# A recommendation tower with table lookups by one-hot matmul: ScalarE makes part of the one-hots, and the first group's values are spread in two parts

## The edit

1. **One-hots on ScalarE.** For the first half of the batch, the c = 1 one-hot of tables 2, 4, 5 and 7, for the second half that of tables 1 to 8, are made by ScalarE, in two instructions: `|125 + p - low|` (Abs), a wait for it, then `relu(1 - that)`. VectorE makes only c = 0 there. The four of the first half stand ahead of `round_dense`; those of the second half stand behind `spread_group` (tables 1 and 2 in group 1, 6 and 7 in group 2), behind `copy_z` (3 and 4 in group 1, 8 in group 2) and behind the first `relu1` of group 2 (5). A `look_up` and the second load of the low digits wait for both engines' semaphores.
2. **Group 0 spread in two parts.** The copies that read none of the last two tables' values (all of chunks 0 to 3 and two vectors of chunk 4; 14 copies) start once seven tables are looked up and release the transposes of chunks 0 to 3 (`spread_ready`). Six copies for the other five vectors wait for all nine (`late_spread`) and are waited for by the transposes of chunk 4.
3. **`last_coef`** is made for four `k` after table 4, four after table 6 and eight after table 8, none after table 2.

```diff
+def reads_late(f):
+
+    return any(first_value(f) < (s + 1) * D and first_value(f) + J > s * D for s in ONE_HOT[-LATE:])
...
-def spread_runs():
+def spread_runs(chosen):
...
-            fs = list(range(lo + odd, hi, 2))
+            fs = [f for f in range(lo + odd, hi, 2) if chosen(f)]
             while fs:
                 n = 1
-                while n < len(fs) and first_value(fs[n]) == first_value(fs[0]) + 13 * n:
+                while n < len(fs) and fs[n] == fs[0] + 2 * n and first_value(fs[n]) == first_value(fs[0]) + 13 * n:
...
-RUNS = spread_runs()
+LATE = 2
+RUNS = spread_runs(lambda f: True)
+assert not any(reads_late(f) for f in range(FM))
+EARLY_RUNS, LATE_RUNS = spread_runs(lambda f: not reads_late(f)), spread_runs(reads_late)
...
-LAST_COEF_AT = (2, 4, 6, 8)
+LAST_COEF_AT = {4: 4, 6: 4, 8: 8}
+HOTS_BEHIND_RELU = {2: (5,)}
+HOTS_BEHIND_SPREAD = {1: (1, 2), 2: (6, 7)}
+HOTS_BEHIND_Z = {1: (3, 4), 2: (8,)}
...
+ACT_HOTS = ((2, 4, 5, 7), tuple(range(1, NSMALL)))
+
+
+def vector_hots(half, n):
+
+    return sum(2 - (m in ACT_HOTS[h]) for h in range(half + 1) for m in range(NSMALL if h < half else n + 1))
+
+
+def scalar_hots(half, n):
+
+    return sum(m in ACT_HOTS[h] for h in range(half + 1) for m in range(NSMALL if h < half else n + 1))
...
@@ load_low (SyncE) @@
-                    sp.wait_ge(onehot_ready, 2 * NSMALL)
+                    sp.wait_ge(onehot_ready, vector_hots(0, NSMALL - 1))
+                    if ACT_HOTS[0]:
+                        sp.wait_ge(act_onehot, scalar_hots(0, NSMALL - 1))
...
@@ ScalarE @@
+            def scalar_onehot(half, n):
+
+                act.wait_ge(low_in[n // 3], 16 * (half + 1))
+                if half > 0:
+                    act.wait_ge(onehot_used, NSMALL + n + 1)
+                act.activation(onehot[:, n, 1, :], low_h[0:RC, n, :], ACT.Abs, scale=-1.0,
+                               bias=low_sb[:, 1:2]).then_inc(distance_done, 1)
+                act.wait_ge(distance_done, scalar_hots(half, n))
+                act.activation(onehot[:, n, 1, :], onehot[:, n, 1, :], ACT.Relu, scale=-1.0,
+                               bias=one_sb).then_inc(act_onehot, 1)
...
+            def spread_group(g, p):
+                act.wait_ge(gathered[p], gathered_by(g))
+
+                if g == 0:
+                    act.wait_ge(looked_up, NSMALL - LATE)
+                    copy_runs(g, p, EARLY_RUNS).then_inc(spread_ready, 1)
+                act.wait_ge(looked_up, NSMALL * (g // 2 + 1))
+                if g == 0:
+                    copy_runs(g, p, LATE_RUNS).then_inc(late_spread, 1)
+                else:
+                    copy_runs(g, p, RUNS).then_inc(spread_ready, 1)
...
+            for n in ACT_HOTS[0]:
+                scalar_onehot(0, n)
             round_dense()
...
                             relu1(g - 1, i)
+                            if i == 0:
+                                for n in HOTS_BEHIND_RELU.get(g, ()):
+                                    scalar_onehot(1, n)
                 if g < GROUPS - 1:
                     spread_group(g + 1, 1 - p)
+                for n in HOTS_BEHIND_SPREAD.get(g, ()):
+                    scalar_onehot(1, n)
...
                 copy_z(g, p)
+                for n in HOTS_BEHIND_Z.get(g, ()):
+                    scalar_onehot(1, n)
...
@@ VectorE, make_onehot @@
-                for c in range(2):
+                for c in range(1 if n in ACT_HOTS[u // 2] else 2):
...
@@ TensorE, look_up, the loop over the nine tables, transpose_values @@
-                pe.wait_ge(onehot_ready, 2 * (u // 2 * NSMALL + n + 1))
+                pe.wait_ge(onehot_ready, vector_hots(u // 2, n))
+                if scalar_hots(u // 2, n) > 0:
+                    pe.wait_ge(act_onehot, scalar_hots(u // 2, n))
...
-                    for k in range(made, made + K // len(LAST_COEF_AT)):
+                    for k in range(made, made + LAST_COEF_AT[n]):
...
                 if i == 2:
+                    if g == 0:
+                        pe.wait_ge(late_spread, 1)
                     pe.wait_ge(product_ready, NC * g + 2)
```

More of the change, by code:

```diff
@@ L132, in shape_constants @@
     high_digit = np.broadcast_to(np.arange(DMAX), (P, DMAX))
-    return slot_mask, np.concatenate([slot_block, half, low_digit, high_digit], 1).astype(np.float32)
+    one = np.ones((P, 1))
+    return slot_mask, np.concatenate([slot_block, half, low_digit, high_digit, one], 1).astype(np.float32)
 def dlrm_tower(nc, ids, ids_d, small_tables, tables, x0_m, x0_l, dense_t, alpha, w_hv, w1z, w1d, w2, b2, w3,
@@ L393, in round_dense, with copy_runs @@
                 act.activation(w1d_sb[:, :], w1d_f, ACT.Copy).then_inc(dense_high, 1)
-            def spread_group(g, p):
-                act.wait_ge(gathered[p], gathered_by(g))
-                act.wait_ge(looked_up, NSMALL * (g // 2 + 1))
+            def copy_runs(g, p, runs):
                 last = None
-                for f0, count, i0, width in RUNS:
+                for f0, count, i0, width in runs:
                     for odd in range(2):
@@ L409, in spread_group @@
                         last = act.activation(dst, src, ACT.Copy)
-                last.then_inc(spread_ready, 1)
+                return last
+            def spread_group(g, p):
[8 more added lines that the diff above has]
+                    copy_runs(g, p, RUNS).then_inc(spread_ready, 1)
             def window(g, i0, count, width):
```

8 lines of the change are left out of this document (6 added, 2 removed).

## The program it belongs to

```python
e = jnp.stack([tbl_0[ids[:, 0]], ..., tbl_15[ids[:, 15]]], axis=1)
A = jnp.repeat(x0, s, axis=1)
Bm = jnp.repeat(xl, f, axis=2).reshape(b, s * f, d)
z = jnp.einsum('bnh,bnd,nk,khd,kd->bkh', A, Bm, alpha, w, hv[..., 0])
h = jnp.concatenate([z.reshape(z.shape[0], -1), dense_ctx], axis=1)
h = jnp.maximum(h @ W_top1 + b_top1, 0.0)
h = jnp.maximum(h @ W_top2 + b_top2, 0.0)
y = h @ W_top3
```

## Where the time went without the edit

| | |
|---|---|
| three runs | 196.53, 197.52, 198.72 us (median 197.52) |
| the profiled execution, its own time | 195.42 us |
| its span, first to last instruction | 193.6 us |
| TensorE matmul / weight loads busy | 164.8 us (85%) / 123.2 us (64%) |
| VectorE busy | 148.5 us (77%), 171 instructions |
| ScalarE busy | 65.8 us (34%), 211 instructions |
| GpSimd busy | 110.4 us (57%), of it 109.0 us in 112 gathers |
| DMA | 26.63 MB, mean 138 GB/s |

### Its profile

How to read it: one execution, slowest core, us unless ns; L and a number is a source line. 1 busy time by engine, 2 the same in 40 slices (tenths; PEclk the granted TensorE clock), 3 DMA queues, 4 the chain that set the end, 5 groups by cost and what they waited for, 6 DMA issues and landing times.

```text
span 193.6 us, 5077 instructions
## 1 busy us (share of the span) xinstructions
PE 164.8 (85%) x2170; PEld 123.2 (64%) x2170; DVE 148.5 (77%) x171; ACT 65.8 (34%) x211; POOL 110.4 (57%) x119
## 2 busy tenths in 40 slices
PE   0456996368969998998979999999999899899992
PEld 0445996336757676676757777867667566575681
DVE  3697699788999989999898779687993993795000
ACT  3693051902411353134111811271136227311322
POOL 4788777777777877777777777777773000000000
PEclk9999999657999999999999999999999999999999
DMA  5689999993299969501990099109918920000000
GB/s 117 203 294 349 261 222 224 232 246 84 70 330 251 237 167 204 153 10 11 222 219 13 9 206 224 31 7 214 231 14 172 218 54 0 3 0 0 3 0 2
DMA packets 16402, 26.63 MB, mean 138 GB/s; under 512 B 4060, under 2 KB 6620, under 8 KB 16252
## 3 DMA queue, kind: packets, MB, share of 16 engines
q1 hardware_dynamic: 12460, 25.22, 53.3%
q0 software_dynamic: 3632, 1.06, 4.5%
q10 hardware_dynamic: 288, 0.04, 0.1%
HBM read 26.26 MB, written 0.05 MB: 136 GB/s over the span
## 4 chain that ended last, share of the span: by engine, by line
PE 60%; DVE 25%; issue 7%; DMA 3%; ACT 3%; SPq 1%; DVEq 0%; ACTq 0%
PE bank L679 16%; PE bank L700 14%; DVE prod L586 14%; PE bank L710 11%; PE bank L635 11%; DVE onehot L531 4%; PE bank L669 3%; DVE picked L543 3%; PE bank L694 3%; DMA prod<-small_tables 3%; ACT spread L409 2%; DVE prod L503 1%; DVE parts L507 1%; PE bank L618 1%; DVE e_all L547 1%
## 5 line engine op out<-in xcount | busy, mean ns | idle before, releaser
L338 POOL DMA_INDIRECT e_all<-tbl,ids_sb x112 | 109.0, 973 | 35.3 <-issue 33.8
L586 DVE TENSOR_TENSOR prod<-x_main,bank 128x2048 f32<-128x2048 f32 x32 | 72.2, 2279 | 8.7 <-issue 7.5
L679 PE MATMUL bank<-prod,coef 128*32 128x256 f32 x640 | 44.1, 394 | 8.6 <-DVE prod L586 8.5
L635 PE MATMUL bank<-parts,onehot 125*128 125x80 bf16 (+1 forms) x864 | 38.7, 209 | 4.1 <-DVE onehot L531 4.0
L635 PEld LDWEIGHTS bank<-parts,onehot 125*128 125x128 bf16 x864 | 36.6, 106 | 8.0 <-issue 3.4
L409 ACT ACTIVATE spread<-e_all 128x128 f32<-128x128 f32 (+3 forms) x128 | 28.9, 328 | 14.6 <-DMA e_all<-tbl,ids_sb 8.8
L679 PEld LDWEIGHTS bank<-prod,coef 128*32 128x32 f32 x640 | 17.1, 111 | 22.8 <-DVE prod L586 9.0
L710 PE MATMUL bank<-h_sb,w_sb 128*128 128x256 f32 x128 | 31.5, 390 | 0.0
L700 PE MATMUL bank<-z_sb,w1z_sb 128*128 128x256 f32 x128 | 30.3, 379 | 0.0
L710 PEld LDWEIGHTS bank<-h_sb,w_sb 128*128 128x128 f32 x128 | 23.2, 189 | 8.3 <-issue 4.1
L419 ACT ACTIVATE h_sb<-bank 128x512 f32<-128x512 f32 x16 | 9.6, 597 | 52.7 <-PE bank L700 52.7
(11 more groups left out here) (41 smaller groups left out, 59.8 us busy)
## 6 DMA issues: line engine op xcount, KB each, us to landing
x_main<-x_m SPq DMA_DIRECT2D x16, 512.0 KB
x_last<-x_l SPq DMA_DIRECT2D x32, 256.0 KB
low_h<-low_dram SPq DMA_DIRECT2D x6, 768.0 KB, 8.4
e_all<-tbl,ids_sb POOLq DMA_INDIRECT x112
x_last<-dense_t SPq DMA_DIRECT2D x1, 1024.0 KB, 10.6
prod<-small_tables SPq DMA_DIRECT2D x1, 672.0 KB, 5.4
w1z_sb<-w1z SPq DMA_DIRECT2D x1, 512.0 KB, 18.5
w_sb<-w SPq DMA_DIRECT2D x1, 512.0 KB, 16.8
```

The costliest lines, as they stand in the source:

```text
L338: pool.indirect_dma_start(out=e_all[:, t * E + s * D:t * E + (s + 1) * D], out_offset=None, in_=tables[s], in_offset=bass.IndirectOffsetOn ...
L586: dve.tensor_tensor(prod[:, c, :, :], x0[:, p, :, :], value_bank(g, c // 2)[:, c % 2 * GB:(c % 2 + 1) * GB].unsqueeze(1).broadcast_to([P, ...
L635: last = pe.matmul(look_ps[i % 2][:, t * w:(t + 1) * w], onehot[:, n, c, at:at + P], parts[:, part, col:col + w], start=(t == 0 and c == 0 ...
L679: last = pe.matmul(z_ps[p][32 * q:32 * q + 32, a * GB:(a + 1) * GB], coef[:, c, 4 * a + q, :], prod[:, c, 4 * a + q, :], start=(c == 0 and ...
```

## Forecast, written ahead of the run

It took VectorE to bound up to 38 us, then mostly TensorE, with GpSimd's gathers a third stream. Terms 2.9 (start) and 1.1 (groups 1 and 2) summed to 4.0 us, 2.0% less: median 193.5 us, range 191.0 to 196.8.

## Measured

The kernel now needs 0.78% less time.

| | before | changed |
|---|---|---|
| median, 20 runs each | 196.31 us (194.53 to 198.72) | 195.05 us (193.16 to 196.49) |
| ratio | | 0.9922, 95% interval 0.9899 to 0.9945 |
| a second group of runs | 196.14 us | 194.02 us, ratio 0.9907 (0.987 to 0.9945) |
| profiled execution: own time, span | 195.42, 193.6 us | 195.55, 193.7 us |
| VectorE / ScalarE busy | 148.5 / 65.8 us | 144.1 / 92.2 us |

The time lies in the stated range (191.0 to 196.8) and the sign is right, but the gain is 1.5 us by the ratio, not 4.0. That is less than 1%, the case to which the prediction gave 0.15. Executions more than 1.5% above the fastest of their kernel are left out of the ratios. The profiled execution shows no gain at all, and that will turn out to be the most useful thing about it.

A forecast was written before the change was run, and what follows sets the result against it.

The forecast's parts named there:

- The third stream, GpSimd: GpSimd's gathers: one lands up to 5.7 us after its issue, and no step on other engines makes it earlier.
- The price of a pair: Two one-hots on ScalarE, four activations of 1024 columns: 2.3 us, bounds 2.0 and 3.75 us.
- ScalarE late: Rival: pairs dearer than 2.5 us delay the contraction at 77.4; at 3.6 us a pair, +3 us, 200.5; chance 0.07.
- The start, term 2.9 us: Group 0's start: first product at 35.2 instead of 38.12 us, 2.9 us earlier.
- The walk: Step-by-step forecast of the start's lookups, picks and one-hots from 17.17 us to the first product at 35.2.
- Lookup 8 to 30.3: Start: the lookup of table 8 ends at 30.3 us, its pick at 31.35, against 33.07 before.
- with the 5.7 us of the 28th it lands at 29.3: Start: the 14th gather, issued by 23.59, lands at 29.3 us; bounds 23.6 and 33.15.
- The gathers cap this gain at 2.9 us: Group 1's spread still begins at 47.13 on its gathers, so 1.6 us more from a faster clock would be lost.
- Groups 1 and 2, term 1.1 us: Eight one-hots fewer on VectorE count at three places on the chain; gain 1.1 us.
- ends at 58.9 and with 5.7 lands at 64.6: Group 2: the 42nd gather's issue ends at 58.9, it lands at 64.6; ScalarE's work behind up to 0.9 us late.
- The gathers come late: Rival: 14th gather lands at 31 to 33, group 2 as late; gain 1.9 to 3.6, middle 2.7 us, 194.8; chance 0.13.
- TensorE stays slow longer: Rival: the slow pace of the first lookups lasts to 27 us; gain 2.8 us, 194.7; chance 0.13.

The follow-up runs named there:

- relief: Both remedies kernel, with x0 and last-chunk loads also held for group 0's gathers, dense weights and group 1's last chunk for group 1's: ratio 0.9816, median 192.82 us.

## Afterwards

### Why the prediction was right in sign and too large

- **What bounds the kernel.** Right for the start; and that VectorE counted in three later places. The third stream, GpSimd, I named and then used as a cap at one place only, group 1. It was the cap at group 2 that mattered.
- **The price of a pair**: 2.3 us forecast, 2.22 measured. ScalarE was not late by its own work, and "ScalarE late" did not happen.
- **The start, term 2.9 us: measured 1.5** (first product 36.61 for 35.2). The walk has picks 5 to 7 within 0.1 us (and picks 3 and 4 by 0.7 too early). Two steps failed. "Lookup 8 to 30.3" failed: a halt in TensorE's instruction stream started it at 30.67 in the profile, where the walk has 29.3, and between 30.4 and 31.1 in six of the others. I had not seen it in the trace of before, and it is hardly to be seen there: the weight loads of lookup 7 stop for 0.11 us after the 17th of 24 and go on at 29.99. By the 16 records above, the place is 8 records ahead of lookup 8 in that kernel, that is after the 16th; TensorE came to it late and lost next to nothing. And "with the 5.7 us of the 28th it lands at 29.3" was mis-sized: 7.3 us, at 31.2. The second alone would have cost little: where it was removed (relief), the first product moved by 0.8 us only, since split_dense stands behind lookup 8.
- **"The gathers cap this gain at 2.9 us"**: right as a mechanism (transposes of group 1 waited 0.15 us for a spread that began at 47.32), but with 1.5 gained it had only that to cap. Moving it to 42.76 gained nothing.
- **Groups 1 and 2, term 1.1 us: measured a loss of 1.6 us in one profile, a gain of 0.9 in another.** The saving on VectorE was real (waits for products 3.1 to 1.5). The step that failed is "ends at 58.9 and with 5.7 lands at 64.6": the issue ended at 59.9 and 59.05, and the landing took 8.5 and 7.3 us, so that the data came 3.8 and 1.7 us late. I had counted 0.2 of 0.44 us lost for it. With two pairs (4.4 us) behind the spread, what is late beyond the slack goes straight to the lookup of table 1. Taking that pair away from behind it, or the load off the DMA, turned the gain of 0.8 to 0.9% into 1.7 to 1.8%. With the pair ahead of the spread the term measures 1.3 us, a little more than the 1.1 forecast; with the low digits in parts alone it measures 0.9, as in the changed kernel's second profile.
- **Rivals.** "The gathers come late" (0.13) is what happened, but I let it act at the first copy and take 0.2 us off the second term, not turn its sign. Its "against", that fewer transfers are queued at 24 us than at 41, did not hold: the 14th gather took 7.3 us to land and the 28th 4.9. "TensorE stays slow longer" was not seen in the changed kernel's two profiles but in four of the other profiles: until about 27 us (low digits in parts, loads held back at the start), 29 (no one-hots on ScalarE) and past 32 (last_coef as before). Slow until 27, the first product still came at 36.20 and 35.85. How much of the spread of times it makes was not measured.
- **Open.** What ends the halt. In each of the nine profiles with a plain halt one packet of the instruction queue (0.02 MB) passes ahead of it, between 26.5 and 28.2 us, and TensorE goes on 2.5 to 2.9 us after that packet (2.8 in the trace of before). That fits a fetch of instructions that the engine waits for; no run moved the fetch by itself, so it is argued and not shown. What times the packet is open too: in the nine it passes between 0.4 us before and 0.7 us after the start of lookup 7, in the other four 1.1 to 4.6 us before it.
